# A graph and expert layer stack: folded message weight and old-state gates made ahead in the state update

## The chip, the cores and the metric

One core of a Trainium2 chip runs the whole program in one launch. The metric is the device time in microseconds (us) of that core, median of three runs. Engines run their own instruction streams and meet at semaphores: TensorE (PE in the profile), VectorE (DVE), ScalarE (ACT), GpSimd (POOL) and SyncE (SP), which here only issues transfers. All waits are written out by hand.

## The reference, cut to what matters

3125 nodes of width 256, 53125 edges. The first of four layers is a message layer with a gated update; the change is in it.

```
edge_in = concatenate([h[row], h[col], edge_attr])        # h = layernorm(x)
msg = relu(edge_in @ W1.T + b1) @ W2.T + b2
agg = segment_sum(msg, row)
gx = agg @ W_ih.T + b_ih
gh = h @ W_hh.T + b_hh
r = sigmoid(xr + hr);  z = sigmoid(xz + hz);  n = tanh(xn + r * hn)
x = x + (1 - z) * n + z * h
```

After it come a router with eight experts (top 2), a graph attention layer over the same edges by destination, and a small expert layer.

## The kernel before

Nodes are 25 tiles (`NT`) of 125 rows (`T`); edges are sorted on the chip by source tile into 440 blocks (`EB`) of 128 records of 66 words in DRAM (64 attributes, the node's place in its tile, the other node's number), and by destination tile into a second table `recs2`. `phase` opens a stage: all functions called with the same `side` share one block, and each appends to each engine's program in the order in which they are called in `build`. An engine works its program in that order, so what stands first on an engine blocks what follows, whichever function it belongs to. A stage ends when all engines are done.

The stages that the change touches:

- **Preparation.** SP loads the keys and the attributes of edge groups 0 and 1, and fills both tables with blanks (`fill_records`). VectorE finds each edge's position (`spread_edges` with `ds_` by source, 26 groups of 16 columns), then normalises the nodes (`node_phase`), then `dd_` by destination. `send_records` has SP load for each group from the third on the attributes, the two other words and the positions, three transfers, into one of two buffers; GpSimd sends a group as 16 indirect scatters of 128 records. ScalarE brings the block-to-tile numbers to `src_tile` and loads x.
- **Messages** (`message_phase`), 440 blocks, 20 in flight. For each: a record load by SP (two blocks in one), a gather by GpSimd of the other node's row, a one-hot matrix of the nodes (VectorE, `mark`, L573), its transposition (TensorE L626) and ScalarE's copy of it as bf16 (L606), the attribute product (L632, f32, two passes), three bf16 products that pick the node's own row from three 16-bit pieces (L634), sum (L581), relu (L611), the segment product with the one-hot (L642, f32) and its addition to `m.acc` (L587). `pipelined` runs the steps at fixed lags. ScalarE packs the attributes of two blocks ahead of their transposition (L598, L624).
- **State update** (`gru_phase`): for a tile the sums and the old state are copied and transposed, the sums multiplied by W2 and given the edge count times b2, transposed again, multiplied by W_ih, the old state by W_hh; VectorE adds biases and mixes. The sums leave the message stage with the edge count in column `D`. In the same stage SP fills the token table with zeros (`fill_tokens`) and GpSimd sends groups 0 to 8 of `recs2` (`scatter_records`, `EARLY = 9`); groups 9 to 25 go in the expert stage.
- **Router**: normalises, chooses experts; SP loads 16 MB of expert weights.

## Time and profile before

| | us |
|---|---|
| median of three runs | 2975.66 (2973.40 to 2978.98) |
| profiled execution, its own time | 2979.39 |
| span of the profiled execution | 2977.5 |
| preparation / messages / state update / router / experts | 599 / 631 / 205 / 58 / 425 |

The span starts with the first instruction and ends with the last; rows give starts in us from its start. "PEclk" is the granted TensorE clock as a share of full speed, "DMA share" how busy the sixteen transfer engines were. "Idle before" is the wait of an engine ahead of a group of instructions, with what ended it. Issues of transfers are rows of the queue (SPq, ACTq) and are not busy time.

### The profile page before, as it was taken

How to read it: one execution, taken by the hardware profiler on the slowest of the kernel's cores; microseconds unless marked ns; L12 is line 12 of the kernel's file. 1: busy time of each engine (PE TensorE's matmuls, PEld its weight loads, DVE VectorE, ACT ScalarE, POOL GpSimd, SP SyncE). 2: the span in 40 equal slices, each digit the busy share in tenths (PEclk: the TensorE clock that was granted, in tenths of full speed). 3: DMA queues.
4: the chain of work that ended last, by engine and by line, in shares of the span. 5: the costliest groups of instructions: out<-in, count | busy, mean ns of one | idle time of the engine just before them, and what ended most of it. 6: DMA issues, size and time to landing. Idle time of an engine off the chain costs nothing. (4 is left out here: it accounts for less than half of the span.)

```text
span 2977.5 us, 53318 instructions
## 1 busy us (share of the span) xinstructions
PE 1940.8 (65%) x10366; PEld 1546.1 (52%) x10367; DVE 1753.1 (59%) x5814; ACT 993.0 (33%) x3238; POOL 1896.0 (64%) x2013
## 2 busy tenths in 40 slices
PE   0015000089999999998365999990556676666787
PEld 0002000077878778665365999990345554555455
DVE  8728860067777777567331222224768887888556
ACT  0001000055555555433201333330334454544442
POOL 3767777767766666477157777737367777777320
PEclk9998555599999999999557999995779899988799
DMA  6244222144444444500622111113244444446100
GB/s 243 49 102 94 56 49 56 42 125 129 121 116 118 115 116 115 158 1 1 226 58 63 37 38 38 36 32 77 61 98 106 106 106 105 106 105 126 14 14 30
DMA packets 336233, 252.06 MB, mean 85 GB/s; under 512 B 252811, under 2 KB 291907, under 8 KB 333682
## 3 DMA queue, kind: packets, MB, share of 16 engines
q0 software_dynamic: 82816, 146.48, 19.1%
q1 hardware_dynamic: 245456, 97.32, 12.8%
q10 hardware_dynamic: 7842, 7.06, 0.8%
q14 instruction: 91, 0.75, 0.1%
q8 instruction: 28, 0.46, 0.1%
HBM read 189.45 MB, written 60.54 MB: 84 GB/s over the span
## 5 line engine op out<-in xcount | busy, mean ns | idle before, releaser
L1372 POOL DMA_INDIRECT sb_a_got<-scratch_table,sb_a_rec x464 | 449.7, 969 | 176.3 <-issue 121.3
L558 POOL DMA_INDIRECT sb_m_got<-scratch_b_table,sb_m_rec x440 | 419.1, 952 | 198.0 <-DVE sb_m_msg L581 92.6
L1925 POOL DMA_INDIRECT scratch_recs<-sb_rec,sb_ss_pos x384 | 370.6, 965 | 131.2 <-issue 119.3
L1491 PE MATMUL ps_a_po<-sb_a_got,sb_a_probT 128*125 128x258 f32 x928 | 291.5, 442 | 180.0 <-issue 120.2
L380 POOL DMA_INDIRECT scratch_recs<-sb_sd_rec,sb_sd_pos x272 | 272.0, 1000 | 95.3 <-issue 81.5
L1491 PEld LDWEIGHTS ps_a_po<-sb_a_got,sb_a_probT 128*125 128x125 f32 x928 | 178.0, 213 | 232.0 <-issue 162.0
L642 PE MATMUL ps_m_seg<-sb_m_msg,sb_m_oh 128*125 128x257 f32 x880 | 263.6, 381 | 17.8 <-issue 17.4
L632 PE MATMUL ps_m_pre<-sb_w1c,sb_m_attrT 128*128 128x256 f32 x880 | 262.9, 380 | 0.3 <-ACT sb_m_ohT L606 0.3
L624 PE MATMUL ps_m_pt<-sb_ident,sb_m_attr 128*128 128x128 f32 x220 | 60.6, 276 | 300.5 <-issue 300.5
L581 DVE TENSOR_TENSOR sb_m_msg<-ps_m_pre,sb_m_got 128x256 f32<-128x256 f32 x440 | 186.7, 424 | 104.0 <-PE ps_m_pre L634 101.6
L587 DVE TENSOR_TENSOR sb_acc<-sb_acc,ps_m_seg 125x257 f32 x440 | 186.1, 423 | 68.8 <-issue 39.4
L634 PE MATMUL ps_m_pre<-sb_a,sb_m_ohT 125*128 x1320 | 217.6, 272 | 0.0
L1117 PEld LDWEIGHTS ps_e_ph<-sb_e_tokT,sb_e_wg 128*128 128x128 f32 x1792 | 212.5, 195 | 8.3 <-ACT sb_e_tokT L1139 5.5
L1117 PE MATMUL ps_e_ph<-sb_e_tokT,sb_e_wg 128*128 128x128 f32 x1792 | 213.0, 278 | 4.9 <-ACT sb_e_tokT L1139 3.7
L1456 ACT ACTIVATE sb_a_score<-sb_a_score,sb_a_top 125x256 f32<-125x256 f32 x232 | 117.8, 508 | 278.0 <-DVE sb_peak L1425 220.5
L1146 ACT ACTIVATE sb_e_hid<-ps_e_ph,sb_b1s 128x128 f32<-128x128 f32 x448 | 121.9, 383 | 265.2 <-PE ps_e_ph L1117 265.2
L1168 DVE TENSOR_TENSOR sb_e_ans<-ps_e_py,sb_e_b 128x256 f32<-128x256 f32 x56 | 23.8, 425 | 311.1 <-PE ps_e_py L1127 311.1
L1127 PE MATMUL ps_e_py<-sb_w2s,sb_e_hid 128*128 x896 | 202.5, 379 | 0.0
L611 ACT ACTIVATE sb_m_msg<-sb_m_msg 128x256 f32<-128x256 f32 x440 | 185.5, 422 | 46.6 <-DVE sb_m_msg L581 31.4
L624 PEld LDWEIGHTS ps_m_pt<-sb_ident,sb_m_attr 128*128 128x128 f32 x220 | 31.1, 141 | 303.4 <-issue 300.6
L632 PEld LDWEIGHTS ps_m_pre<-sb_w1c,sb_m_attrT 128*128 128x128 f32 x880 | 167.0, 190 | 25.6 <-ACT sb_m_ohT L606 0.6
L598 ACT COPY sb_m_attr<-sb_m_rec 128x128 f32<-128x128 f32 x220 | 68.5, 311 | 324.7 <-DMA sb_m_rec<-scratch_recs 324.7
(330 smaller groups left out, 4566.4 us busy)
## 6 DMA issues: line engine op xcount, KB each, us to landing
scratch_recs<-sb_fs_blank SPq DMA_DIRECT2D x11, 1320.0 KB, 16.5
sb_m_rec<-scratch_recs SPq DMA_DIRECT2D x220, 66.0 KB
sb_rec<-in_edge_attr SPq DMA_DIRECT2D x26, 512.0 KB
sb_w1s<-in_L_ffn_W SPq DMA_DIRECT2D x8, 1024.0 KB, 12.9
sb_w2s<-in_L_ffn_W SPq DMA_DIRECT2D x8, 1024.0 KB, 11.6
sb_a_got<-scratch_table,sb_a_rec POOLq DMA_INDIRECT x464
scratch_tokens<-sb_t_blank SPq DMA_DIRECT2D x7, 1024.0 KB
sb_e_tok<-scratch_tokens SPq DMA_DIRECT2D x56, 128.0 KB, 2.0
```

What stands on the lines that cost most here:

```text
L380: nc.gpsimd.indirect_dma_start(out=recs, out_offset=bass.IndirectOffsetOnAxis(ap=pos[b][:, g:g + 1].bitcast(U32), axis=0), in_=rec[b][:, g ...
L558: nc.gpsimd.indirect_dma_start(out=got[b][:, :], out_offset=None, in_=b_table, in_offset=bass.IndirectOffsetOnAxis(ap=rec[b // 2][:, b % 2 ...
L581: nc.vector.tensor_tensor(msg[b % 4][:, 0:D], p_pre[b % 2][:, 0:D], got[b][:, :], ALU.add).then_inc(added, 1)
L587: nc.vector.tensor_tensor(tile_of(m.acc, t), tile_of(m.acc, t), p_seg[b % 2][:, 0:D + 1], ALU.add).then_inc(taken, 1)
L632: nc.tensor.matmul(p_pre[b % 2][:, 0:D], attrT[b // 2 % 2][:, :], w[:, b % 2, :], start=True, stop=False)
L634: last = nc.tensor.matmul(p_pre[b % 2][:, 0:D], ohT[b % 4][:, :], tile_of(m.a, t)[:, i * D:(i + 1) * D], start=False, stop=(i == 2))
L642: nc.tensor.matmul(p_seg[b % 2][:, 0:D + 1], oh[b][:, :], msg[b % 4][:, :], start=True, stop=True).then_inc(summed, 1)
L1117: last = nc.tensor.matmul(p_h[b][j // 4][:, (j % 4) * B:(j % 4 + 1) * B], wg[b][:, i, j * B:(j + 1) * B], tokT[b][:, i, :], start=(i == 0) ...
L1127: last = nc.tensor.matmul(p_y[b][:, 0:D], hid[b][:, j, :], tile_of(w2s, e * 8 + j), start=(j == 0), stop=(j == 7))
L1372: nc.gpsimd.indirect_dma_start(out=got[b][:, h, :], out_offset=None, in_=table, in_offset=bass.IndirectOffsetOnAxis(ap=rec[b][:, h, 1:2].b ...
L1491: last = nc.tensor.matmul(p_o[b % 2][:, 0:HC], probT[b % 4][:, h * T:(h + 1) * T], got[b][:, h, :], start=(h == 0), stop=(h == 1))
L1925: nc.gpsimd.indirect_dma_start(out=recs, out_offset=bass.IndirectOffsetOnAxis(ap=at.bitcast(U32), axis=0), in_=rec[b][:, g, :], in_offset= ...
```

## The change

The message layer's second weight is multiplied into W_ih once, at the start (`fold_weights`: W2 with W_ih, b2 with W_ih), so the update multiplies the plain sums by one folded matrix `m.fold`. What was edge count times b2 becomes count times the folded bias row. That row and the row of b_ih are cut into three 16-bit pieces each, twelve rows in all with repetitions (`m.fold_parts`), and so is the count (`count`); one bf16 product of 12 rows adds them. The old state's share of the gates, h @ W_hh.T with its biases, is computed for all tiles in the preparation stage (`load_hidden`, `hidden_gates`), stored to DRAM as `gates`, and loaded tile by tile in the update. `load_gru` is gone.

In the message stage the record load becomes two transfers (two words, then the attributes, each to its own buffer), the packing is gone, ScalarE makes a bf16 copy of the one-hot (`narrow`), and TensorE transposes that; later steps have one more block of lag. The sums are zeroed in the first five marks instead of at the end of preparation. The blank fills are 22 pieces instead of 11. Of the 26 groups of `recs2`, 6 go in the update stage, 2 in the router stage and 18 in the expert stage. `bring_buckets` holds what was ScalarE's part of `spread_edges`.

The core of the diff (context of removed lines left out in the update):

```diff
-EARLY = 9
+EARLY, MIDDLE = 6, 8
...
-    some, some2 = 40, 29
+    some, some2 = 20, 29
...
-                sp.dma_start(rec[b][:, :, :], recs[bass.ds(q * B, 2 * B), :].rearrange("(h p) c -> p h c", h=2)
-                             ).then_inc(rec_in[b], 16)
+                two = recs[bass.ds(q * B, 2 * B), :].rearrange("(h p) c -> p h c", h=2)
+                with nc.allow_non_contiguous_dma(reason="two words of each record"):
+                    sp.dma_start(tail[b][:, :, :], two[:, :, EA:REC]).then_inc(rec_in[b], 16)
+                sp.dma_start(attr[b][:, :, :], two[:, :, 0:EA]).then_inc(rec_in[b], 16)
...
+                if isinstance(k, int) and q < 5:
+                    nc.vector.memset(m.acc[:, 5 * q:5 * q + 5, 0:D + 1], 0.0).then_inc(zeroed, 1)
+                    nc.vector.memset(m.acc[:, 5 * q:5 * q + 5, D + 1:D + 2], 1.0)
+                nc.vector.tensor_scalar(oh[b][:, :], m.ramp[:, 0:T], tail[b // 2][:, b % 2, 0:1], None,
...
-            pipelined(dve, EB, [(7, take, NT - 1), (4, add), (0, mark)], U, m.src_tile)
+            pipelined(dve, EB, [(8, take, NT - 1), (5, add), (0, mark)], U, m.src_tile)
...
-            def pack(k, b):
+            def narrow(k, b):
                 q = U * k + b
-                if b % 2 == 0:
-                    act.wait_ge(rec_in[b // 2], 16 * (k + 1))
-                    after(act, turned, q - 3)
-                    nc.scalar.copy(attr[b // 2 % 2][:, :, :], rec[b // 2][:, :, 0:EA]).then_inc(packed, 1)
+                act.wait_ge(marked, q + 1)
+                after(act, turned, q - 3)
+                nc.scalar.copy(thin[b % 4][:, :], oh[b][:, :]).then_inc(thinned, 1)
...
-                pe.wait_ge(marked, q + 1)
+                pe.wait_ge(thinned, q + 1)
                 after(pe, copied, q - 1)
                 if b % 2 == 0:
-                    pe.wait_ge(packed, (U // 2) * k + b // 2 + 1)
-                    nc.tensor.transpose(p_t[b // 2 % 2][:, 0:B], attr[b // 2 % 2][:, :, :].rearrange("p h a -> p (h a)"),
+                    pe.wait_ge(rec_in[b // 2], 32 * (k + 1))
+                    nc.tensor.transpose(p_t[b // 2 % 2][:, 0:B], attr[b // 2][:, :, :].rearrange("p h a -> p (h a)"),
                                         m.ident[:, :])
-                nc.tensor.transpose(p_oh[b % 2][:, 0:B], oh[b][:, :], m.ident[:, :]).then_inc(turned, 1)
+                nc.tensor.transpose(p_oh[b % 2][:, 0:B], thin[b % 4][:, :], m.ident_b[:, :]).then_inc(turned, 1)
...
-            pipelined(pe, EB, [(6, segment), (3, sum_up, NT - 1), (1, turn)], U, m.src_tile)
+            pipelined(pe, EB, [(7, segment), (4, sum_up, NT - 1), (2, turn)], U, m.src_tile)
...
+            pe.wait_ge(counted, 8)
+
+            def turn(t):
                 after(pe, copied, t)
                 for j in range(2):
+                    nc.tensor.transpose(p_s[t % 2][:, j * T:(j + 1) * T], m.acc[:, t, j * B:(j + 1) * B],
+                                        m.ident[0:T, 0:T])
+                nc.tensor.transpose(p_c[:, 0:T], count[:, t, :],
+                                    m.ident_b[0:T, 0:T]).then_inc(turned, 1)
+
+            def multiply(t):
+                b = t % 2
                 pe.wait_ge(copied, t + 1)
+                after(pe, preact, t - 2)
                 after(pe, pre_n, t - 1)
+                for out, h in ((p_rz[t % 3][:, 0:H], slice(0, H)), (p_n[b][:, 0:D], slice(H, 3 * D))):
+                    for j in range(2):
+                        nc.tensor.matmul(out, sT[b][:, j, :], m.fold[:, j, h], start=(j == 0), stop=False)
+                    last = nc.tensor.matmul(out, cT[b][:, :], m.fold_parts[:, h], start=False, stop=True)
+                last.then_inc(gated, 1)
+            in_order(NT, [(0, turn), (1, multiply)])
...
+            step(nc.vector.memset(count[:, :, :], 1.0))
+            step(nc.vector.tensor_copy(count[:, :, 0], m.acc[:, :, D]))
+            step(nc.vector.tensor_tensor(left[:, :], m.acc[:, :, D], count[:, :, 0], ALU.subtract))
+            step(nc.vector.tensor_copy(count[:, :, 3], left[:, :]))
+            step(nc.vector.tensor_tensor(count[:, :, 6], left[:, :], count[:, :, 3], ALU.subtract))
+            for i in range(3):
+                nc.vector.tensor_copy(count[:, :, 3 * i + 1], count[:, :, 3 * i])
+                nc.vector.tensor_copy(count[:, :, 3 * i + 2], count[:, :, 3 * i]).then_inc(counted, 1)
...
+            in_order(NT, [(2, pre), (3, mix), (2, pre_new)])
...
+            dve.wait_ge(kept, 6)
+            dve.wait_ge(w_in, 64)
+            step = steps(dve, cut, 0)
+            step(nc.vector.tensor_copy(part[0][:, :], m.fold_rows[:, :]))
+            step(nc.vector.tensor_tensor(m.fold_rows[:, :], m.fold_rows[:, :], part[0][:, :], ALU.subtract))
+            step(nc.vector.tensor_copy(part[1][:, :], m.fold_rows[:, :]))
+            step(nc.vector.tensor_tensor(m.fold_rows[:, :], m.fold_rows[:, :], part[1][:, :], ALU.subtract))
+            step(nc.vector.tensor_copy(part[2][:, :], m.fold_rows[:, :]))
+
+        @block.sync
+        def _(sp):
+            sp.dma_start(w[:, :, :], w2.rearrange("(k p) n -> p k n", p=B)).then_inc(w_in, 16)
+            sp.dma_start(wih[:, :, :], w_ih.rearrange("(k p) n -> p k n", p=B)).then_inc(w_in, 16)
+            with nc.allow_non_contiguous_dma(reason="a bias as two columns"):
+                sp.dma_start(col[:, :], b2.rearrange("(k p) -> p k", p=B)).then_inc(w_in, 16)
+            sp.wait_ge(blank, 1)
+            sp.dma_start(m.fold_rows[1:2, H:], b_ih.rearrange("(a d) -> a d", a=1)[:, H:]).then_inc(w_in, 16)
+            sp.wait_ge(cut, 5)
+            for i in range(4):
+                for j in range(3):
+                    sp.dma_start(m.fold_parts[3 * i + j:3 * i + j + 1, :], part[j][i // 3:i // 3 + 1, :]).then_inc(spread, 16)
+            sp.wait_ge(spread, 16 * 12)
...
+            sp.wait_ge(m.folded, 6)
+            sp.dma_start(m.whh[:, :, :], w_hh.rearrange("(k p) n -> p k n", p=B)).then_inc(m.hidden_in, 16)
+            sp.wait_ge(blank, 1)
+            sp.dma_start(m.hidden_rows[0:1, 0:H], b_ih.rearrange("(a d) -> a d", a=1)[:, 0:H]).then_inc(m.hidden_in, 16)
+            sp.dma_start(m.hidden_rows[1:2, :], b_hh.rearrange("(a d) -> a d", a=1)).then_inc(m.hidden_in, 16)
...
+            pe.wait_ge(m.hidden_in, 48)
+            pe.wait_ge(m.fold_kept, 6)
+            pe.wait_ge(m.hn_kept, NT)
+
+            def turn(t):
+                after(pe, kept, 2 * t)
+                for j in range(2):
+                    last = nc.tensor.transpose(p_t[:, j * T:(j + 1) * T], m.hn[:, t, j * B:(j + 1) * B],
+                                               m.ident[0:T, 0:T])
+                last.then_inc(turned, 1)
+
+            def multiply(t):
+                pe.wait_ge(copied, t + 1)
+                for out, h, done in ((p_g[:, 0:H], slice(0, H), wide), (p_t[0:T, 256:512], slice(H, 3 * D), narrow)):
+                    for j in range(2):
+                        nc.tensor.matmul(out, hT[t % 2][:, j, :], m.whh[:, j, h], start=(j == 0), stop=False)
+                    nc.tensor.matmul(out, m.ones[0:2, 0:T], m.hidden_rows[:, h], start=False, stop=True
+                                     ).then_inc(done, 1)
+            in_order(NT, [(0, turn), (0, multiply)])
...
-                    spread_edges(nc, m, "ds_", m.src_f[:, :], m.src_tail[:, :, 0], m.src_pos, B, EB,
-                                 io["src_tile_dram"], m.src_tile[:, :], m.src_placed, side)
+                    m.p_sum = side.ps("p_sum", [B, 512])
+                    m.p_rank = side.ps("p_rank", [B, 512])
+                    spread_edges(nc, m, "ds_", m.src_f[:, :], m.src_tail[:, :, 0], m.src_pos, B, EB, m.src_placed,
+                                 side)
+                    fold_weights(nc, m, io["L0_gnn_W2"], io["L0_gnn_b2"], io["w_ih"], io["L0_gnn_b_ih"], side)
+                    bring_buckets(nc, m, "ds_", io["src_tile_dram"], m.src_tile, EB, side)
                     node_phase(nc, m, io["x"], io["w1ab"], io["L0_gnn_b1"], io["b_table"], side)
+                    load_hidden(nc, m, io["w_hh"], io["L0_gnn_b_ih"], io["L0_gnn_b_hh"], side)
                     send_records(nc, m, io["recs"], view, side)
-                    spread_edges(nc, m, "dd_", m.dst_f[:, :], m.dst_local[:, :], m.dst_pos, 2 * B, PB,
-                                 io["dst_tile_dram"], m.dst_tile[:, :], m.dst_placed, side)
+                    spread_edges(nc, m, "dd_", m.dst_f[:, :], m.dst_local[:, :], m.dst_pos, 2 * B, PB, m.dst_placed,
+                                 side)
+                    hidden_gates(nc, m, io["gates"], side)
+                    bring_buckets(nc, m, "dd_", io["dst_tile_dram"], m.dst_tile, PB, side)
                     message_ready(nc, m, io["w1c"], side)
...
+            m.acc = c.sb("acc", [T, NT, D + 2])
...
+                    scatter_records(nc, m, "se_", io["recs2"], m.dst_pos, m.dst_local, m.src_i, None, side, EARLY,
+                                    MIDDLE)
...
-                scatter_records(nc, m, "sd_", io["recs2"], m.dst_pos, m.dst_local, m.src_i, None, side, EARLY)
+                scatter_records(nc, m, "sd_", io["recs2"], m.dst_pos, m.dst_local, m.src_i, None, side, MIDDLE)
```

SP's program at the start of preparation, before (`sb_fs_blank` is the fill, `sb_rec`, `sb_src_tail` and `sb_ss_pos` a group's loads, `indirect11` the scatters of group 0):

```order
L334 DMA scratch_recs<-sb_fs_blank 128x2640 x10
L336 DMA scratch_recs<-sb_fd_blank 128x58 x16
L1891 UNCONDITIONAL_BRANCH [waits fd_filled]
L73 UNCONDITIONAL_BRANCH [waits tailed]
L73 ISA
L1900 ISA [waits indirect11]
L1900 DMA sb_rec<-in_edge_attr 128x16x64
```

And now (the fold's transfers and `fw_cut`, which VectorE raises in `fold_weights`):

```order
L2036 DMA sb_fold_rows<-in_L_gnn_b_ih 1x256 [waits fw_blank]
L2040 DMA sb_fold_parts<-sb_fw_part 1x16x48 [waits fw_cut]
L2040 DMA sb_fold_parts<-sb_fw_part 1x16x48 x11
L2088 UNCONDITIONAL_BRANCH [waits fw_spread]
L2091 DMA sb_fw_wih<-in_w_hh 128x2x768 [waits fw_mul]
L2093 DMA sb_hg_rows<-in_L_gnn_b_ih 1x512 [waits hg_blank]
L2094 DMA sb_hg_rows<-in_L_gnn_b_hh 1x768
L1840 UNCONDITIONAL_BRANCH
L73 UNCONDITIONAL_BRANCH [waits tailed]
L73 ISA
L1849 ISA [waits indirect12]
L1849 DMA sb_rec<-in_edge_attr 128x16x64
```

Sixteen transfers and two more waits on other engines stand between the fills and the first load of a group.

TensorE's program in the message stage, an even block and what follows, before (`ps_m_pt` and `ps_m_poh` are the transpositions, `ps_m_seg` the segment product):

```order
L634 MATMUL ps_m_pre<-sb_a,sb_m_ohT 128x256
L624 MATMUL ps_m_pt<-sb_ident,sb_m_attr 128x128 [waits m_packed,m_copied,m_marked]
L626 MATMUL ps_m_poh<-sb_ident,sb_m_oh 125x128
L642 MATMUL ps_m_seg<-sb_m_msg,sb_m_oh 125x257 [waits m_taken,m_relued]
L632 MATMUL ps_m_pre<-sb_w1c,sb_m_attrT 128x256 [waits m_added,m_copied]
```

And now:

```order
L641 MATMUL ps_m_pre<-sb_a,sb_m_ohT 128x256
L631 MATMUL ps_m_pt<-sb_ident,sb_m_attr 128x128 [waits m_rec_in3,m_copied,m_thinned]
L633 MATMUL ps_m_poh<-sb_ident_b,sb_m_thin 125x128
L649 MATMUL ps_m_seg<-sb_m_msg,sb_m_oh 125x257 [waits m_taken,m_relued]
L639 MATMUL ps_m_pre<-sb_w1c,sb_m_attrT 128x256 [waits m_added,m_copied]
```

The order is the same; the one-hot's transposition reads bf16 operands, and the f32 segment product still comes right behind it.

## Rows read from the trace of the kernel before

**Rows 1.** Stretches: length, busy of each engine (count), granted clock, DMA share, GB/s.
```profile
0.00:599.00 599.00, 58.83 (x158) 24.41 (x159) 318.07 (x728) 19.67 (x53) 406.40 (x430) 0.74 0.35 86
599.00:1230.00 631.00, 607.00 (x3740) 501.09 (x3740) 455.93 (x1323) 360.85 (x1320) 419.10 (x440) 0.99 0.45 120
1230.00:1435.00 205.00, 171.02 (x650) 108.39 (x650) 119.13 (x277) 63.90 (x152) 149.96 (x172) 0.92 0.11 37
1435.00:1493.00 58.00, 29.44 (x150) 28.98 (x150) 30.45 (x152) 20.87 (x55) 0.00 (x0) 0.50 0.79 290
1591.00:2016.00 425.00, 410.42 (x2800) 386.34 (x2800) 100.17 (x174) 138.00 (x505) 280.95 (x323) 0.98 0.14 38
```

**Rows 2.** Timeline of GpSimd, preparation: start, us, instruction [idle before].
```profile
89.03 0.96 POOL L1925 DMA_INDIRECT scratch_recs<-sb_rec,sb_ss_pos  x1 [0.30 <-issue]
...
109.27 0.96 POOL L1925 DMA_INDIRECT scratch_recs<-sb_rec,sb_ss_pos  x1 [0.30 <-issue]
...
179.79 0.96 POOL L1925 DMA_INDIRECT scratch_recs<-sb_rec,sb_ss_pos  x1 [10.08 <-DMA sb_ss_pos<-sb_src_pos]
...
589.55 0.96 POOL L1925 DMA_INDIRECT scratch_recs<-sb_rec,sb_ss_pos  x1 [0.30 <-issue]
```

**Rows 3.** Timeline of VectorE, its last instruction of `ds_`.
```profile
143.48 0.17 DVE L2011 TENSOR_SCALAR sb_ds_bkt_i<-sb_ds_bkt 128x4 int32<-128x4 f32 x1
```

**Rows 4.** Groups by line, preparation: shapes xcount, busy us, mean ns, idle before.
```profile
L464 DVE TENSOR_TENSOR sb_n_left<-ps_n_pab,sb_a 125x256 f32<-125x256 f32 x25 | 10.6, 424 | 0.9
...
L2044 DVE MEMSET sb_acc<- 125x6425 f32 x1 | 5.4, 5413 | 1.3 <-issue 1.3
```

**Rows 5.** Timeline of the queues of SP and ScalarE, preparation.
```profile
90.15 0.40 SPq L1900 DMA_DIRECT2D sb_rec<-in_edge_attr  x1
...
92.52 2.14 SPq L1904 DMA_DIRECT2D sb_ss_pos<-sb_src_pos  x1
...
156.84 0.38 SPq L1900 DMA_DIRECT2D sb_rec<-in_edge_attr  x1
...
156.52 0.32 ACTq L438 DMA_DIRECT2D sb_x<-in_x  x1
```

**Rows 6.** Timeline of VectorE and TensorE, first blocks of the message stage.
```profile
601.10 0.48 DVE L573 TENSOR_SCALAR sb_m_oh<-sb_ramp,sb_m_rec 128x125 f32<-128x125 f32 x2 [2.03 <-DMA sb_m_rec<-scratch_recs]
...
607.55 0.42 DVE L581 TENSOR_TENSOR sb_m_msg<-ps_m_pre,sb_m_got 128x256 f32<-128x256 f32 x1 [5.30 <-PE ps_m_pre L634]
...
604.47 0.45 PE L624 MATMUL ps_m_pt<-sb_ident,sb_m_attr 128*128 128x128 f32 x1 [300.54 <-issue]
```

**Rows 7.** Timeline of TensorE (PE products, PEld weight loads), inside the message stage.
```profile
902.12 0.49 PE L634 MATMUL ps_m_pre<-sb_a,sb_m_ohT 125*128 x3
902.45 0.27 PE L626 MATMUL ps_m_poh<-sb_ident,sb_m_oh 128*125 128x128 f32 x1
902.57 0.59 PE L642 MATMUL ps_m_seg<-sb_m_msg,sb_m_oh 128*125 128x257 f32 x2
...
902.46 0.30 PEld L642 LDWEIGHTS ps_m_seg<-sb_m_msg,sb_m_oh 128*125 128x125 f32 x2
```

**Rows 8.** Groups by line, 1511 to 1591: products of one column (clock 0.50).
```profile
L1044 PE MATMUL ps_b_pb<-sb_b_shift,sb_w1s 128*128 128x1 f32 x256 | 54.8, 352 | 15.5 <-DMA sb_b1s<-in_b_cols 15.5
```

**Rows 9.** Groups by line, state update.
```profile
L738 PE MATMUL ps_g_prz<-sb_gru_w_ih,sb_g_aggT 128*125 128x512 f32 x100 | 47.0, 592 | 0.0
...
L800 DVE TENSOR_TENSOR sb_g_rz<-ps_g_prz,sb_gru_b_ih 125x512 f32<-125x512 f32 x25 | 17.1, 684 | 1.6 <-PE ps_g_pn L744 1.6
```

**Rows 10.** Update and experts: tiles (ns min/median/max, first to last start), VectorE's end, a stretch.
```profile
L380 POOL DMA_INDIRECT scratch_recs<-sb_sg_rec,sb_sg_pos x144: 957/962/1212, 1233.5 to 1429.7; - x144
...
L380 POOL DMA_INDIRECT scratch_recs<-sb_sd_rec,sb_sd_pos x272: 957/962/1484, 1592.7 to 1966.4; - x136
...
1412.19 0.43 DVE L821 BATCH_NORM_STATS2 sb_stats<-sb_x 125x6 f32<-125x256 f32 x1
...
1232.00:1254.00 22.00, 19.94 (x77) 13.14 (x78) 4.12 (x9) 9.16 (x21) 16.56 (x23) 0.86 0.89 335
```

More of the change, by code:

```diff
@@ L699, in _ @@
+            for t in range(NT):
+                after(sp, pre_n, t - 3)
+                sp.dma_start(gate[t % 4][:, :], gates[t * T:(t + 1) * T, :]).then_inc(gate_in[t % 4], 16)
         @block.tensor
         def _(pe):
-            pe.wait_ge(w_in, 96)
-            def turn(k, b):
-                t = 2 * k + b
-                pe.wait_ge(staged, t + 1)
+            pe.wait_ge(counted, 8)
+            def turn(t):
                 after(pe, copied, t)
                 for j in range(2):
-                    nc.tensor.transpose(p_sh[:, j * T:(j + 1) * T], sums[b][:, j * B:(j + 1) * B], m.ident[0:T, 0:T])
-                for j in range(2):
-                    last = nc.tensor.transpose(p_sh[:, (2 + j) * T:(3 + j) * T], hid[b][:, j * B:(j + 1) * B],
-                                               m.ident[0:T, 0:T])
-                last.then_inc(turned, 1)
@@ L2043, in _, with bring_buckets @@
                 nc.vector.memset(m.w1c[(1 - h) * EA:(2 - h) * EA, h, :], 0.0)
-            nc.vector.memset(m.acc[:, :, :], 0.0)
+def bring_buckets(nc, m, name, bucket_dram, row, blocks, shared=None):
+    with phase(nc, shared) as a:
+        stored = a.sem(name + "stored")
+        block = a.block()
+        @block.scalar
+        def _(act):
+            act.wait_ge(m.bucketed[name], 1)
+            with nc.allow_non_contiguous_dma(reason="a few hundred block numbers"):
+                act.dma_start(bucket_dram.rearrange("(i p) -> p i", p=B), m.bucket[name][:, :]).then_inc(stored, 16)
+            act.wait_ge(stored, 16)
+            act.dma_start(row[:, :], bucket_dram.rearrange("(a n) -> a n", a=1)[:, 0:blocks]).then_inc(stored, 16)
+            act.wait_ge(stored, 32)
@@ new lines, in load_hidden, with _ @@
+def load_hidden(nc, m, w_hh, b_ih, b_hh, shared=None):
+    H = 2 * D
+    with phase(nc, shared) as a:
+        m.hidden_rows = a.sb("hg_rows", [2, 3 * D])
+        blank = a.sem("hg_blank")
+        block = a.block()
+        @block.gpsimd
+        def _(pool):
+            nc.gpsimd.memset(m.hidden_rows[:, :], 0.0).then_inc(blank, 1)
+        @block.sync
+        def _(sp):
+            sp.wait_ge(m.folded, 6)
[3 more added lines that the diff above has]
+            sp.dma_start(m.hidden_rows[1:2, :], b_hh.rearrange("(a d) -> a d", a=1)).then_inc(m.hidden_in, 16)
```

296 lines of the change are left out of this document (147 added, 149 removed).

## The prediction, made before the changed kernel was run

> **What bounds the kernel now.** I first split the span into its stages [rows 1], because a change in one stage is worth what that stage's last wait is worth. Five stages are touched: preparation (0 to 599), messages (599 to 1230), state update (1230 to 1435), router (1435 to 1493) and experts (1591 to 2016).
>
> In preparation GpSimd is the bound. Its last scatter starts at 589.55, and a group of 16 takes 20.24 us (89.03 to 109.27), 1.265 a scatter [rows 2]. The one long hole is before 179.79, where GpSimd waits 10 us for a load of positions [rows 2]. TensorE is busy for 59 us of 599 and VectorE is finished early [rows 1].
>
> In the message stage TensorE is the bound: busy 607 of 631 us at full clock [rows 1]. The timeline inside a block shows its work without holes [rows 7]. GpSimd is busy 419 us, VectorE 456 [rows 1]; a block takes 631/440 = 1.43.
>
> In the state update it is GpSimd again, and by little. VectorE stops at 1412.6, but the stage goes on to 1435 because nine groups of scatters run until 1429.7 [rows 10]. So a faster update alone brings about nothing; the number of groups in the stage (`EARLY`) decides. In the router stage GpSimd does nothing, in the expert stage TensorE is busy 410 of 425 [rows 1].
>
> **The change part by part.**
>
> *Preparation: a wait is put ahead of SP's loads.* This is the largest term. Before, SP goes from the fills straight to the loads for group 2. Now `fold_weights` stands between: SP waits for `fw_cut` at 5, then sends twelve small transfers, then waits for them, and then come the three transfers of `load_hidden`. VectorE makes `fw_cut` only after it has placed all 26 groups of `ds_`, since its program is in order; before, that ended at 143.65 [rows 3]. GpSimd has loads only for groups 0 and 1 and is through with them at 89.0 [rows 2]. Queued behind the waiting SP are the edge attributes, tails and positions of group 2 and everything after; GpSimd waits for these.
> When does SP get through? The five steps on 2x768 elements have their nearest row in a subtraction of 256 elements, 0.42 us [rows 4]; by that alone they are 2.1 us, by three times that 6.4; I take 3.9, as part of each is fixed, so 147.6. Twelve issues of 0.40, the length of a plain one [rows 5], end at 152.5. A small load lands in about 2 (VectorE waited 2.03 for one) [rows 6], so 154.5. Three more issues make 156. Before, SP happened to issue a group's loads at 156.84, just behind the x transfer that ScalarE had issued at 156.52 [rows 5], and GpSimd got them at 179.79 [rows 2], 23 us after. The x transfer stands at the same place now. Against a longer delay speaks that no scatter runs beside it; for one, that 768 KB of `w_hh` are ahead in the queue. The lower end is a group whose loads meet no x: issued from 90.15 to 94.66 [rows 5], plus 2 to land, which gives a restart at 163; the upper end I put at 190. I take 177, near the row that has the same neighbour.
> At 179.79 the kernel before has done 6 groups; the new one has done 2 at its restart. The cost is 4 x 20.24 = 81.0, less 2.8 for a restart at 177: **+78** (64 to 91). After the restart the rate is the same, the positions of all groups being ready.
> The other new work of the stage is hidden. The fold itself (6 products and 6 copies) runs before 143 on idle engines. The old-state gates are 25 tiles; on TensorE at its lower clock level a two-half product of 512 columns takes twice the 1.88 us of the update's [rows 9] (47.0 over 25 tiles), so an estimate with the 256-column one, the bias rows and ScalarE's copies is 9 to 10 us a tile, 240 in all, from about 305. They end near 550, and the last scatter now starts near 668. That cover is 118 us; if a tile took 15 us it would be gone. The destination bucket numbers move behind them and still come before 600. Smaller fill pieces move the same bytes: nothing, as GpSimd waits for VectorE anyway.
>
> *Messages: bf16 transposition.* The transposition of the one-hot moves 128 columns of f32 in 0.11 us (902.45 to 902.57) [rows 7]. The bf16 products of 256 columns start 0.11 apart (three from 902.12 to 902.45) [rows 7], so 128 bf16 columns would move in 0.053: 440 x 0.053 = 23.5 us if only the moving counts. But the next item on TensorE is the f32 segment product (order below), and its weight load starts at 902.46, when the transposition starts, not before; the product starts at 902.57 [rows 7]. How long must such a load take? The products of a single column [rows 8] answer: 256 of them with 256 loads in 54.8 us are 0.214 each at the lower clock level, 0.107 at the upper. So a step costs the longer of its own columns and the next weight load, and the segment load still takes 0.107 beside a transposition of 0.053. On the other side of the transposition stands a step of 0.107 too. The gain is 0 by this and 23.5 by the moving columns; I take **0**, since rows 7 and 8 meet in the same number.
> The Trainium skill ("TensorE: Matmul & The Clock Gate", section "LDWEIGHTS (loading the stationary operand)") has a weight load's time go with its columns alone, P/1.2 ns, or 104 ns for 125 columns, whatever the type. By that the sum would be the same as with 0; by the columns moved it would be 23.5 less. The trace agrees with it at 0.107 for 128 columns [rows 8].
> The rest of the stage: ScalarE loses 220 packings and gains 440 narrowings of half their size; it was busy 361 of 631 us [rows 1], so it stays below TensorE even with 140 more. SP issues two transfers for a pair, 0.8 us of 2.8. Neither is late. The zeroing of the sums (5.41 us in one piece [rows 4], hidden before under the scatters) now lies in the first five marks, 1.08 each. The first sum was taken at 607.55 before [rows 6]; five marks with zeroing from 601.5 end at 608.8, so 1.3 later. TensorE clears the last stage's semaphores first, and begins only at 604.47 [rows 6]; 13 more of them are up to 2 us, partly beside the marks. Together **+2** (1 to 5).
>
> *State update.* A group here takes (1429.7 - 1233.5 - 15 x 1.265)/8 = 22.15 [rows 10]. Six in place of nine: **-66.5**. For that the update must end before the sixth group, near 1366 on the old scale. TensorE a tile: one two-half product of 512 columns, 1.88 with its tail [rows 9], one of 256, three transpositions and two 12-row products, some 3.2 us net of overlap. VectorE: 0.68 for the gate sum [rows 9], seven steps on 256 elements at 0.42 to 0.46, and waits: 4.2 us. 25 x 4.2 + 8 to fill = 113, so it ends near 1343: 23 us of cover. The zero tokens, 7 MB, now stand behind the last gate load; they took the 22 us from 1232 to 1254 [rows 10] and would end near 1354, 12 before the scatters.
>
> *Router and experts.* Two groups are 1.6 + 22.15 + 19 + 3 = 46 us in a stage of 58 without GpSimd work: 0, at most +8 if their landings wait behind the 16 MB of weights (transfer engines 0.79 busy [rows 1]). The eighteenth group of the expert stage ends at 1966.4 + 1 + 22.15 = 1990, before 2016: 0 [rows 1, 10].
>
> **Sum.** 2979.4 (own time of the profiled execution, span 2977.5) + 78 + 0 + 2 - 66.5 = 2992.9. The median of the runs is 3.7 below that execution, so **2989**. This case's own range, from 64 to 91 for the first term and the small ones, is 2975 to 3003. About 0.2% (6 us) is what a measurement of this kernel can tell from no change.
>
> **The rivals.**
> 1. *The bf16 transposition gives its columns back.* For it: at 902.57 no row has an f32 load beside a shorter product at the upper clock level. Against it: the single-column products [rows 8]. Time: 2989 - 23 = 2966, the other side of 2975.7. It decides when the segment's weight load takes under 0.08 us beside a product. Chance 0.18.
> 2. *The update falls to TensorE's lower clock level.* In the stage the granted clock was 0.92 of full with TensorE busy 171 of 205, but in the router stage it was 0.50 [rows 1]. With less work a tile, TensorE idles a quarter of the time. At the lower level a tile takes 6.3 us, the update ends at 1230 + 8 + 158 = 1396 and the stage is 30 longer: 3019. Chance 0.10.
> 3. *SP's wait is hidden after all*, so that only the update's gain is left, as the change's words have it: the fold would have to be cut before 89. Then 2911. The order excludes it unless VectorE takes the cut ahead of the placing. Chance 0.03.
> 4. *The 880 loads of records press on the gathers*, the transfer engines being 0.45 busy in that stage [rows 1]: a block at 1.46 instead of 1.43 is 13 us, 3002, and it decides only if gathers land over 20 blocks late. Chance 0.07.
>
> **How the numbers follow.** The forecast has 0.62. Below 2969.7 (faster by over 0.2%) lie two thirds of rival 1 and rival 3: 0.15. Within 0.2% (2969.7 to 2981.6) lie the rest of rival 1 and a fifth of the forecast, 0.17. Slower is 0.68. The range 2961 to 3005 leaves out rival 3, most of rival 2 and the edges of the others, near 0.2.
>
> **What would show it.** Right: GpSimd's third group starts near 177 instead of 89 and waits for a load; the stage ends near 677; TensorE's pair of blocks still takes 2.72 us; the update stage is 138 us and ends with GpSimd. Wrong: scatters without a hole at 89; a pair of 2.61; a clock well under 0.9 in the update; or an update that ends after its scatters.

## The result, and the profile after

The kernel after takes 2999.58 us (median of 4 runs, 2998.06 to 3000.81), the kernel before, run beside it, 2977.32 (2973.4 to 2981.83). The ratio is 1.0074, with a 95% interval from 1.0057 to 1.0091: slower by 0.7%. The forecast was 2989, in a range of 2961 to 3005, with 0.68 on slower.

The profiled execution took 2998.06 (span 2996.2). Its stages, cut at the first instruction of each on any engine, with the columns of [rows 1] (length, busy time of TensorE, its weight loads, VectorE, ScalarE, GpSimd, then granted clock, DMA share, GB/s):

```profile
0.00:685.75 685.75, 294.55 (x532) 113.03 (x533) 316.36 (x729) 57.17 (x135) 405.24 (x432) 0.62 0.38 92
685.75:1311.48 625.73, 606.37 (x3740) 500.92 (x3740) 465.93 (x1334) 391.82 (x1540) 416.44 (x441) 0.99 0.49 116
1311.48:1453.40 141.92, 104.72 (x325) 47.60 (x325) 90.40 (x211) 37.72 (x101) 100.02 (x115) 0.87 0.36 121
1453.40:1513.40 60.00, 29.44 (x150) 28.99 (x150) 30.94 (x153) 20.92 (x55) 31.65 (x38) 0.50 0.78 281
```

Cut in the same way, the kernel before has its stage starts at 598.92, 1230.44, 1434.93 and 1493.56. The difference by stage, beside the terms of the prediction:

| stage | before | after | difference | predicted |
|---|---|---|---|---|
| preparation | 598.9 | 685.75 | +86.8 | +78 |
| messages | 631.5 | 625.7 | -5.8 | +2 |
| state update | 204.5 | 141.9 | -62.6 | -66.5 |
| router | 58.6 | 60.0 | +1.4 | 0 |
| all that follows | 1483.9 | 1482.8 | -1.1 | 0 |
| span | 2977.5 | 2996.2 | +18.7 | +13.5 |

**Preparation.** Timelines answer to [rows 2] and [rows 5]: that of GpSimd (start, length, instruction, idle before it and its releaser), VectorE's last step of the cuts, and the queues of SP and ScalarE.

```profile
182.80 0.96 POOL L1874 DMA_INDIRECT scratch_recs<-sb_rec,sb_ss_pos  x1 [94.16 <-DMA sb_ss_pos<-sb_src_pos]
```

```profile
146.43 0.55 DVE L2027 CAST sb_fw_part<-sb_fold_rows 2x768 bf16<-2x768 f32 x1
```

```profile
52.44 0.37 SPq L2036 DMA_DIRECT2D sb_fold_rows<-in_L_gnn_b_ih  x1
147.00 7.59 SPq L2040 DMA_DIRECT2D sb_fold_parts<-sb_fw_part  x12
156.83 0.41 SPq L2091 DMA_DIRECT2D sb_fw_wih<-in_w_hh  x1
...
158.32 0.41 SPq L1849 DMA_DIRECT2D sb_rec<-in_edge_attr  x1
158.98 7.34 SPq L1852 DMA_DIRECT2D sb_rec<-sb_src_tail  x1
166.46 7.57 SPq L1853 DMA_DIRECT2D sb_ss_pos<-sb_src_pos  x1
...
156.13 0.32 ACTq L438 DMA_DIRECT2D sb_x<-in_x  x1
```

GpSimd stands still for 94 us. The releaser is a load of positions that is issued only at 166.46, at the end of everything that SP has to do first. In the kernel before the load for the same group is issued at 70.86:

```profile
70.86 2.43 SPq L1904 DMA_DIRECT2D sb_ss_pos<-sb_src_pos  x1
```

The chain goes back from there: the scatter waits for the load, the load for SP, SP for its twelve small transfers, these for VectorE's cuts. Most of it is waiting: SP issues nothing from 52.8 to 147.00, when the cuts are ready. In the tile view of this stage, the row of the positions gives the start of the last scatter and the sum of such waits:

```profile
L1874 POOL DMA_INDIRECT scratch_recs<-sb_rec,sb_ss_pos x384: 954/958/1192, 182.8 to 676.4; - x192
...
  DMA sb_ss_pos<-sb_src_pos: 98.6, 6
```

From the last scatter's start to the next stage 9.35 us pass, as before (589.55 to 598.92).

**Messages.** The timeline of TensorE, with its weight loads (PEld), answers to [rows 7]:

```profile
986.26 0.27 PE L631 MATMUL ps_m_pt<-sb_ident,sb_m_attr 128*128 128x128 f32 x1
986.37 0.22 PE L633 MATMUL ps_m_poh<-sb_ident_b,sb_m_thin 128*125 128x128 bf16 x1
986.42 0.65 PE L649 MATMUL ps_m_seg<-sb_m_msg,sb_m_oh 128*125 128x257 f32 x2
986.91 0.59 PE L639 MATMUL ps_m_pre<-sb_w1c,sb_m_attrT 128*128 128x256 f32 x2
...
988.98 0.27 PE L631 MATMUL ps_m_pt<-sb_ident,sb_m_attr 128*128 128x128 f32 x1
...
986.37 0.29 PEld L649 LDWEIGHTS ps_m_seg<-sb_m_msg,sb_m_oh 128*125 128x125 f32 x2
```

A pair of blocks takes 986.26 to 988.98, 2.72 us, as before. The bf16 transposition does hand over after 0.05 us (986.37 to 986.42) instead of 0.11. But the segment product that follows then keeps TensorE for 0.49 (986.42 to 986.91), where it had kept it for 0.43: its weight load began at 986.37 in any case. The group rows of the segment product's 880 passes and of their weight loads give the means, 407 ns a pass and 188 a load:

```profile
L649 PE MATMUL ps_m_seg<-sb_m_msg,sb_m_oh 128*125 128x257 f32 x880 | 286.1, 407 | 11.3 <-issue 11.0 <-DVE sb_acc L595 0.3
...
L649 PEld LDWEIGHTS ps_m_seg<-sb_m_msg,sb_m_oh 128*125 128x125 f32 x880 | 130.4, 188 | 15.5 <-issue 14.7 <-ACT sb_m_msg L618 0.7
```

**State update.** The tiles of the three scatters (ns min/median/max, first to last start) and VectorE's last instruction answer to [rows 10]; GpSimd's first instruction of the router stage follows.

```profile
L380 POOL DMA_INDIRECT scratch_recs<-sb_sg_rec,sb_sg_pos x96: 954/959/1165, 1314.6 to 1442.9; - x96
...
L380 POOL DMA_INDIRECT scratch_recs<-sb_se_rec,sb_se_pos x32: 954/958/1001, 1454.8 to 1495.0; - x32
...
L380 POOL DMA_INDIRECT scratch_recs<-sb_sd_rec,sb_sd_pos x288: 952/959/1464, 1613.7 to 2007.5; - x144
```

```profile
1426.31 0.43 DVE L770 BATCH_NORM_STATS2 sb_stats<-sb_x 125x6 f32<-125x256 f32 x1
...
1453.49 0.20 POOL L370 COPY sb_se_rec<-sb_dst_local 128x16 f32<-128x16 f32 x1 [9.62 <-POOLq L135]
```

The compute ends at 1426.7, 115 us after the stage's start, and GpSimd still ends the stage. The granted clock of 0.87 is a mean: from 1330 to 1410, while TensorE works through its tiles, it is full, and from 1427 to the end, with TensorE idle, it is 0.50. One stretch from the middle, in the columns of the first view:

```profile
1350.00:1370.00 20.00, 20.00 (x65) 9.20 (x64) 17.08 (x40) 7.25 (x20) 15.23 (x18) 1.00 0.31 93
```

### The profile page after: what moved, and what is told of

Read it like the earlier page. It is cut to its first block and busy times, and to the rows that moved or that the text cites. A ratio compares the mean times of both kernels' runs of the same rounds, so it can differ in the third digit from the quotient of the medians.

```text
span 2996.2 us, 54032 instructions
## 1 busy us (share of the span) xinstructions
PE 2119.1 (71%) x10415; PEld 1581.6 (53%) x10416; DVE 1737.4 (58%) x5763; ACT 1036.5 (35%) x3490; POOL 1886.8 (63%) x2015
## 3 DMA queue, kind: packets, MB, share of 16 engines
HBM read 198.16 MB, written 70.14 MB: 90 GB/s over the span
## 5 line engine op out<-in xcount | busy, mean ns | idle before, releaser
L561 POOL DMA_INDIRECT sb_m_got<-scratch_b_table,sb_m_tail x440 | 416.4, 946 | 195.8 <-issue 118.3
L380 POOL DMA_INDIRECT scratch_recs<-sb_sd_rec,sb_sd_pos x288 | 287.0, 996 | 100.8 <-issue 86.1
L649 PE MATMUL ps_m_seg<-sb_m_msg,sb_m_oh 128*125 128x257 f32 x880 | 286.1, 407 | 11.3 <-issue 11.0
L587 DVE TENSOR_TENSOR sb_m_msg<-ps_m_pre,sb_m_got 128x256 f32<-128x256 f32 x440 | 186.5, 424 | 96.8 <-PE ps_m_pre L641 90.9
L595 DVE TENSOR_TENSOR sb_acc<-sb_acc,ps_m_seg 125x257 f32 x440 | 186.1, 423 | 59.0 <-issue 34.7
L618 ACT ACTIVATE sb_m_msg<-sb_m_msg 128x256 f32<-128x256 f32 x440 | 185.3, 421 | 25.1 <-DVE sb_m_msg L587 24.5
L605 ACT CAST sb_m_thin<-sb_m_oh 128x125 bf16<-128x125 f32 x440 | 134.8, 306 | 141.8 <-DVE sb_m_oh L579 141.7
L1076 PEld LDWEIGHTS ps_e_py<-sb_w2s,sb_e_hid 128*128 128x128 f32 x896 | 166.0, 190 | 20.3
L1343 DVE TENSOR_SCALAR sb_a_mark<-sb_a_mark,sb_a_got 128x125 f32<-128x125 f32 x464 | 125.5, 328 | 83.4 <-DMA sb_a_got<-scratch_table,sb_a_rec 81.8
```

Of the source, the lines that this page charges most:

```text
L380: nc.gpsimd.indirect_dma_start(out=recs, out_offset=bass.IndirectOffsetOnAxis(ap=pos[b][:, g:g + 1].bitcast(U32), axis=0), in_=rec[b][:, g ...
L561: nc.gpsimd.indirect_dma_start(out=got[b][:, :], out_offset=None, in_=b_table, in_offset=bass.IndirectOffsetOnAxis(ap=tail[b // 2][:, b % ...
L587: nc.vector.tensor_tensor(msg[b % 4][:, 0:D], p_pre[b % 2][:, 0:D], got[b][:, :], ALU.add).then_inc(added, 1)
L595: nc.vector.tensor_tensor(sums, sums, p_seg[b % 2][:, 0:D + 1], ALU.add).then_inc(taken, 1)
L649: nc.tensor.matmul(p_seg[b % 2][:, 0:D + 1], oh[b][:, :], msg[b % 4][:, :], start=True, stop=True).then_inc(summed, 1)
L1076: last = nc.tensor.matmul(p_y[b][:, 0:D], hid[b][:, j, :], tile_of(w2s, e * 8 + j), start=(j == 0), stop=(j == 7))
```

## The experiments

The kernel before was run again beside the experiments: it took 2971.27 beside the first four and 2975.98 beside the others. Ratios are to these. A difference to the kernel after is the difference of two ratios, times 2977.

### Does SP's wait make the preparation longer?

`e1_sp_free`, of the kernel after:

```
         @block.sync
         def _(sp):
-            sp.wait_ge(cut, 5)
-            ... twelve transfers of fold_parts, wait
         @block.scalar
         def _(act):
+            act.wait_ge(cut, 5)
+            ... the same, and load_hidden's three loads
```

> The kernel after with one change: the twelve transfers of the cut pieces, the wait ahead of them and the three loads of the hidden layer's weights and bias rows are on ScalarE's queue, so SP goes on to the record loads at once. My theory (SP's wait on the cuts holds back the record loads, and that is the whole of the longer preparation): first record load near 92 us as before, GpSimd's restart back near 93 us or up to 116, the message stage starts near 600 to 625 in place of 686, and the time falls by 60 to 86, to 2914 to 2940. A second theory (the load of x, which took 23 us of DMA in before, keeps GpSimd waiting wherever the loads stand): restart at 166 or later, message stage at 669 or later, time within 17 us of 2999.6. A third (the twelve small transfers and ScalarE's waits now hold ScalarE's side of the chain back instead): the gates or the layer norm end later, visible as idle of ScalarE ahead of L394 and a time between the two.

Measured: 2907.72 us, ratio 0.9779 (0.9758 to 0.98), so 88 us less than the kernel after; by the spans (2996.2 to 2915.2) it is 81. SP's queue and the scatters (timeline and tile view of this kernel):

```profile
70.14 0.40 SPq L1849 DMA_DIRECT2D sb_rec<-in_edge_attr  x1
...
72.26 2.06 SPq L1853 DMA_DIRECT2D sb_ss_pos<-sb_src_pos  x1
...
171.40 0.32 ACTq L438 DMA_DIRECT2D sb_x<-in_x  x1
```

```profile
L1874 POOL DMA_INDIRECT scratch_recs<-sb_rec,sb_ss_pos x384: 953/959/1393, 90.0 to 593.9; - x192
...
  DMA sb_ss_pos<-sb_src_pos: 7.4, 5
```

The wait of 94 us is gone, the scatters start at 90.0, and the message stage at 603.3 instead of 685.75. The first theory holds (60 to 86 were expected; the spans lie inside, the ratios 2 beyond). The expectation's 92 us for the first record load was the next group's row: the load comes at 70.14, and in the kernel before the positions of that group follow at 70.86. The third is seen only as a delay without a price: ScalarE issues the load of x at 171.40 instead of 156.13, and nobody on the path waits for it.

### How much of it is the load of x?

`e2_x_early`, of the kernel after:

```
+def load_x(nc, m, x, shared=None):
+            act.dma_start(m.x[:, :, :], ...).then_inc(m.x_in, 16)
 def node_phase
-            act.dma_start(m.x[:, :, :], ...).then_inc(x_in, 16)
```

> The kernel after with one change: the load of x is issued by ScalarE at the very start. If the distance from the first record load (158 us) to GpSimd's restart (182.8) holds the load of x as a rival of the record loads, the restart comes at 166 to 170 and the whole falls by 13 to 17 us, to 2983 to 2987. If the distance is the record loads' own time, the restart stays at 180 to 183 and the time within 3 us of 2999.6.

Measured: 2984.65 us, ratio 1.0046 (1.0031 to 1.0061), 8 us under the kernel after; the profiled spans differ by 14. Timelines of SP and GpSimd:

```profile
161.75 0.41 SPq L1859 DMA_DIRECT2D sb_rec<-in_edge_attr  x1
162.41 6.41 SPq L1862 DMA_DIRECT2D sb_rec<-sb_src_tail  x1
168.96 1.90 SPq L1863 DMA_DIRECT2D sb_ss_pos<-sb_src_pos  x1
```

```profile
172.87 0.96 POOL L1884 DMA_INDIRECT scratch_recs<-sb_rec,sb_ss_pos  x1 [62.82 <-DMA sb_ss_pos<-sb_src_pos]
```

From the first record load to the restart it now takes 11.1 us (161.75 to 172.87) instead of 24.5 (158.32 to 182.80): 13.4 of that distance came with the load of x. It saves less than expected, since SP gets there 3.4 us later: with x loaded first, the cuts are sent from 151.33 on instead of 147.00. The measured gain lies at or under the lower end of what was expected (13 to 17), but within what two intervals leave.

### What ends the update stage?

`e3_nine_groups`, of the kernel after, and `e4_before_six`, of the kernel before, exchange the two kernels' groups:

```
e3, of the kernel after
-EARLY, MIDDLE = 6, 8
+EARLY, MIDDLE = 9, 9        # and no scatter in the router phase
e4, of the kernel before
-EARLY = 9
+EARLY, MIDDLE = 6, 8
+                    scatter_records(nc, m, "se_", ..., side, EARLY, MIDDLE)
```

> The kernel after with nine groups of the scatter under the state update, none under the router and seventeen under the experts, as the kernel before has them. My theory (the update stage ends with GpSimd's scatter and not with its own work): the update stage goes from 141.9 back to 204 to 208 us, the router stays within 2 of 60.0, and the time rises by 62 to 66, to 3062 to 3066. The rival (the folded weight and the early gates are what shortened the stage): the stage stays at 142 to 150 and the time within 8 of 2999.6.

> The kernel before with six groups of the scatter under the state update, two under the router and eighteen under the experts, as the kernel after has them; nothing else is changed. My theory: with three groups fewer the update stage of before (204.5 us) would end 66 earlier by GpSimd, but its own compute, which ended at 1412.2, now ends it: the stage is 182 to 192 us, and the time 2955 to 2966. The rival (compute of before stretched only because it shares ports or DMA with the scatter): the stage falls to 142 to 150 and the time to 2914 to 2922. That nothing is gained because the two groups put into the router lengthen it by 20 each would give 2977 or more.

Measured: e3 3055.53 us, ratio 1.0285 (1.0264 to 1.0306), 63 above the kernel after. e4 2951.86 us, ratio 0.9931 (0.9915 to 0.9948), 19 below its kernel before. Both times lie 3 to 7 us under the expected ones, and the kernel before ran 6 faster beside them; the difference of e3 and the length of e4's stage lie in what was expected. The tile of the scatters under the update in e3, and the timeline of e4 at the end of its stage:

```profile
L380 POOL DMA_INDIRECT scratch_recs<-sb_sg_rec,sb_sg_pos x144: 954/958/1166, 1313.3 to 1506.7; - x144
```

```profile
1408.38 0.43 DVE L821 BATCH_NORM_STATS2 sb_stats<-sb_x 125x6 f32<-125x256 f32 x1
...
1409.18 0.20 POOL L370 COPY sb_se_rec<-sb_dst_local 128x16 f32<-128x16 f32 x1 [48.60 <-POOLq L135]
```

The four kernels make a square (length of the update stage, us):

| | nine groups | six groups |
|---|---|---|
| update of before | 204.5 | 182.0 |
| folded update | 201.7 | 141.9 |

The folded update alone brings 2.8, the smaller number of groups alone 22.5, the two together 62.6. In e4 GpSimd has been idle for 48.6 us when the compute ends: there the old update is the bound. With nine groups GpSimd is, whichever update is beside it. So the fold and the early gates are worth 40 us, but only to a kernel that has first taken the scatters out of the way. In both kernels the rival falls.

### Does the bf16 transposition bring anything?

`e5_f32_turn`, of the kernel after:

```
-        p_oh = [a.ps(f"m_poh{b}", [T, 1024], BF16) for b in range(2)]
+        p_oh = [a.ps(f"m_poh{b}", [T, 512]) for b in range(2)]
-                nc.tensor.transpose(p_oh[b % 2][:, 0:B], thin[b % 4][:, :], m.ident_b[:, :])...
+                nc.tensor.transpose(p_oh[b % 2][:, 0:B], oh[b][:, :], m.ident[:, :])...
```

> The kernel after, with the one-hot transposed in f32 again as before (the thin bf16 copy is still made, so every wait stays). My theory (the step of TensorE goes by the longer of its product and the weight load beside it, so the columns given up by the bf16 transposition bring nothing): the pair of blocks stays 2.72 us, the message stage stays within 3 us of 625.7, the time within 5 of the kernel after, ratio to before 1.006 to 1.009. The rival (the bf16 transposition is worth its 0.107 us a pair, 23.5 in all, and is what shortened the stage by 5.8): the pair goes to 2.83 and the time rises by 6 to 24, ratio 1.0095 or more.

Measured: 2997.51 us, ratio 1.0068 (1.0054 to 1.0082), not to be told from the kernel after (1.0074). The timeline of TensorE in this kernel:

```profile
986.05 0.27 PE L633 MATMUL ps_m_poh<-sb_ident,sb_m_oh 128*125 128x128 f32 x1
986.16 0.60 PE L649 MATMUL ps_m_seg<-sb_m_msg,sb_m_oh 128*125 128x257 f32 x2
986.60 0.59 PE L639 MATMUL ps_m_pre<-sb_w1c,sb_m_attrT 128*128 128x256 f32 x2
...
988.77 0.27 PE L633 MATMUL ps_m_poh<-sb_ident,sb_m_oh 128*125 128x128 f32 x1
```

Its group rows of the segment product and its weight loads:

```profile
L649 PE MATMUL ps_m_seg<-sb_m_msg,sb_m_oh 128*125 128x257 f32 x874 | 262.0, 381 | 9.9 <-issue 9.9
...
L649 PEld LDWEIGHTS ps_m_seg<-sb_m_msg,sb_m_oh 128*125 128x125 f32 x880 | 130.4, 186 | 14.4 <-issue 13.6 <-ACT sb_m_msg L618 0.7
```

Transposition 0.11 and segment product 0.44, where the kernel after has 0.05 and 0.49; the pair takes 2.72 (986.05 to 988.77). A pass of the segment product is 26 ns shorter here, two of them 0.05 us: what the bf16 transposition gives up, the two passes behind it take. Their weight loads take 186 ns here and 188 there. From the first to the last sum (L595) VectorE's row shows 702.7 to 1313.2, 610.5 us, and 700.3 to 1310.8 in the kernel after, 610.5 too. The transposition takes half as long, and the stage takes the same time.

### What shortened the message stage?

`e6_before_lag`, of the kernel before:

```
-            pipelined(dve, EB, [(7, take, NT - 1), (4, add), (0, mark)], U, m.src_tile)
+            pipelined(dve, EB, [(8, take, NT - 1), (5, add), (0, mark)], U, m.src_tile)
-            pipelined(act, EB, [(5, relu), (2, copy), (0, pack)], U)
+            pipelined(act, EB, [(6, relu), (3, copy), (1, pack)], U)
-            pipelined(pe, EB, [(6, segment), (3, sum_up, NT - 1), (1, turn)], U, m.src_tile)
+            pipelined(pe, EB, [(7, segment), (4, sum_up, NT - 1), (2, turn)], U, m.src_tile)
```

> The kernel before, with the message loop's stages each held one block further apart from the marking, the distances that the kernel after has (take 8, add 5, relu 6, copy 3, segment 7, sum 4, turn 2); nothing else is changed. My theory (the stage got shorter because at a loop's turn TensorE finds its one-hots marked earlier: its idle of 17.4 us over 20 turns fell to 11): the message stage falls by 5 to 9 us, from 620.3 between the first and the last add to 612 to 615, ratio 0.997 to 0.9985. The rival (something else of the change shortened it, as the lighter start of the stage or the smaller records' copy that left ScalarE): the stage stays within 2 us, ratio 0.9993 to 1.0007, or it is longer by the deeper fill, 1 to 3 us.

Measured: 2969.26 us, ratio 0.9983 (0.9974 to 0.9992), 5 us faster. VectorE's additions to the sums (L587) go from 607.3 to 1218.4, 611.1 us; in the kernel before from 611.4 to 1229.7, 618.3. (The expectation's 620.3 is another distance, from the first add to the last; I compare the same rows on both sides.) These rows, of before and of this kernel:

```profile
L587 DVE TENSOR_TENSOR sb_acc<-sb_acc,ps_m_seg x440: 409/423/426, 611.4 to 1229.7; 125x257 f32 x147
```

```profile
L587 DVE TENSOR_TENSOR sb_acc<-sb_acc,ps_m_seg x440: 408/423/426, 607.3 to 1218.4; 125x257 f32 x147
```

The waits of TensorE (us in total, times, longest), of before, of this kernel and of the one after:

```profile
PE ps_m_seg L642 <- issue: 17.4, 20, 1.0
```

```profile
PE ps_m_seg L642 <- issue: 10.4, 20, 0.6
```

```profile
PE ps_m_seg L649 <- issue: 11.0, 20, 0.6
```

The wait at the loop's 20 turns is 7.0 us shorter, and the sums' distance 7.2: one step more of distance between the marking and its users, which the change needed for the narrowing on ScalarE, is what shortened the stage. Why a turn takes 0.5 us instead of 0.9 is not told by these rows.

### A version with both bounds moved, and the end of the update stage

`e7_free_five` is e1 with `EARLY, MIDDLE = 5, 7`; `e8_seven_groups` is the kernel after with `EARLY, MIDDLE = 7, 9`.

> The kernel of the first experiment (the cut transfers and the hidden layer's loads on ScalarE's queue) with five groups of the scatter under the state update, two under the router and nineteen under the experts. The scatter under the update takes 22.1 us a group and ended at 1443.9 in the kernel after, its compute at 1426.7. Theory (two bounds near each other): with five groups the compute ends the update stage, about 116 us after its start plus 4 to 5 of turnover, so the stage is 118 to 123 in place of 141.9, and the experts lengthen by 0 to 6 because nineteen groups end where their compute does; the time is 15 to 24 under the first experiment's, ratio to before 0.970 to 0.973. The rival (the folded update is bound elsewhere, as by the transfers of the gates): the stage stays at 138 or more, ratio 0.976 or more.

> The kernel after with seven groups under the update, two under the router and seventeen under the experts. It asks why 10.5 us pass from the last scatter under the update (1442.9) to the router's first instruction, where nine groups leave 5.2. If an even count of groups costs it (the last pair is issued from the loop's own end rather than from its unrolled tail), seven groups leave 5 to 6 and the stage is 157 to 160. If the scatter under the router costs it (its code follows on GpSimd), they leave 10 to 11 and the stage is 162 to 165.

Measured: e7 2890.05 us, ratio 0.9713 (0.9698 to 0.9728), 20 under e1 and 2.9% faster than the kernel before. Its update stage in the columns of the first view, and in it SP's transfers of the token table's zeros and its wait for them (us in total, times, longest):

```profile
1218.40:1342.50 124.10, 104.71 (x325) 47.60 (x325) 90.44 (x211) 37.73 (x102) 84.15 (x96) 0.92 0.40 138
```

```profile
1315.67 7.75 SPq L934 DMA_DIRECT2D scratch_tokens<-sb_t_blank  x7
```

```profile
SPq L135 <- DMA scratch_tokens<-sb_t_blank: 16.2, 1, 16.2
```

The compute ends at 1333.7, 115 after the start, as expected, but 8.8 us pass until the next stage, not 4 to 5. Two others are later than the compute. SP sends the zeros behind the last gate load and waits until they have landed, at 1339.6 (issued from 1315.67 in 7.75, then 16.2 of waiting). GpSimd's last scatter starts at 1328.6, 14.0 before the next stage. Which of the two holds the stage was not separated, so e7 shows what five groups are worth, but not that its compute is the bound.

How long the stage takes to turn over when GpSimd ends it was asked with e8 (a single execution, 3022.03 us). Its GpSimd at the end of the stage:

```profile
1465.76 0.95 POOL L380 DMA_INDIRECT scratch_recs<-sb_sg_rec,sb_sg_pos  x1 [0.30 <-issue]
1477.57 0.20 POOL L370 COPY sb_se_rec<-sb_dst_local 128x16 f32<-128x16 f32 x1 [10.86 <-POOLq L135]
```

The stage took 164.3, in the second theory's 162 to 165. The odd count does not help, so that theory falls: 11.8 us pass between these two starts, 10.6 in the kernel after (1442.9 to 1453.49), and 5.2 both in the kernel before and in e3, which have no scatter under the router. It hides where GpSimd is early (0.4 us after the compute in e4). But a scatter that follows is not the only difference: `pipelined` runs nine groups partly in a loop and writes out six or seven in full, so the way the ending program is laid out may do it as well. No run has six or seven groups without a scatter behind them, or nine with one. The cause of the 5 us stays open.

## Why the prediction was right, and where its steps missed

The direction, the engine that bounds each stage and the reason of the two large terms were right. The sum was 5 us short of the span's difference, and that is partly luck: three terms missed by 8.8, -7.8 and 3.9, and the first two nearly cancel. The other 5 us between the forecast and the median lie in the executions: the forecast took off 3.9 for the median of before, and the median of after lies 1.5 over its profiled execution.

- *SP's wait, +78, measured +86.8: the mechanism was right, the size off.* e1 gives the term back when the wait leaves SP. The step that missed is the restart at 177, which came at 182.80. SP was through at 158.3 instead of 156: the cuts were ready at 147.0 (147.6 forecast), but the twelve issues took 7.6 us instead of 4.8. From there to the restart it took 24.5 us instead of the 21 assumed. By e2 13.4 of this is the load of x, about what the prediction's own bounds leave for it (21 less 6.5); the 11.1 that e2 has without it are more than the 6.5 that the lower end allows, and there the loads of `w_hh` and of the node weights are still ahead. The other 3 came after the restart: the waits there add up to 4.4 (98.6 less 94.2), and the scatters took 493.6 us from the restart to the last, against 490.4 in the kernel before without its wait (589.55 less 89.03, less 10.08).
- *The gates under the scatters, 0.* The last was stored at 550.5, where 550 was forecast, with 126 us of cover.
- *bf16 transposition, 0: right,* by e5 and by the pair of 2.72. Rival 1 (2966, chance 0.18) is out, since the stage is as long with either transposition. The prediction's reason, that a step takes the longer of its product and the weight load beside it, fits the rows: the segment product's load takes 188 ns with the bf16 transposition ahead and 186 with the f32 one, and its two passes take up the 0.05 that the transposition gave up. The Trainium skill ("TensorE: Matmul & The Clock Gate", section "LDWEIGHTS (loading the stationary operand)") times the load by its columns alone. The trace agrees in that the shorter product left the load of 125 columns as long as it was, 188 ns.
- *Start of the messages, +2: right.* From the stage's start to the first sum it is 14.6 us (685.75 to 700.3), before 12.5 (598.92 to 611.4). *What was missed in the stage is the loop's turn: the sums took 7.8 us less.* The prediction says that neither ScalarE nor SP is late, and never asked what the larger distances do to TensorE; e6 prices that at -7.2. The row was there to be read: TensorE's wait of 17.4 us over 20 turns.
- *Update, -66.5, measured -62.6: right in kind.* The scatters shrank from 196.2 to 128.3 us, -67.9. The step that missed took the stage's end as fixed behind them; it grew by 5.3. The cover of 23 us came out as 17 (1426.7 to 1443.9), since the compute took 115 instead of 113 and the scatters came faster. Rival 2, the lower clock, is out: TensorE had full clock through its tiles, and the 0.87 of the stage comes mostly from the 26 us at 0.50 behind them.
- *Router +1.4 and experts 0,* within "0, at most +8". Rival 3 (SP's wait hidden, 2911) did not happen, but e1 shows its number: its ratio times 2977 is 2911, the time of this change without its wait. Rival 4 (gathers pressed) is out, with 610.5 us for sums that took 618.3.
- *The chances.* The rest of rival 1 and a fifth of the forecast add up to 0.18, not 0.17, which leaves 0.67 for slower.

## What to carry to other kernels

Before a wait goes into an engine's or a queue's program, list what stands behind it there: here a wait for VectorE's cuts and twelve small transfers, put in front of loads that GpSimd was about to need, cost more than the whole shorter update brought, and moving them to the queue beside it made the same change 2% faster than the kernel before. A stage in which two engines end close together pays for a faster one only if the other is moved as well; run both halves of the change apart, or the square above stays hidden. On TensorE look at the weight load beside a product before counting its columns as a gain (here half the time of the transposition brought nothing), and look at the waits at a loop's turn before calling a change of distances free.
